# A graph kernel's first spline stage: two four-knot products weighted ahead of TensorE, in place of one eight-knot product weighted behind it

## The diff under test

The basis weight of the last axis is put on the rows before the product. VectorE multiplies each row by both sides of the last axis, so that 64 features become 128 (side 0, side 1), and TensorE transposes that for both groups of a pair. The weights lie in wb once with the knot of side 0 on partitions 0 to 63 and that of side 1 on partitions 64 to 127, in an order by the last axis, and eight loads bring them there in place of two. One product over 128 partitions then gives 4x64 columns for a group; TensorE reads the weights in place at a register's address (eight values loaded for four pairs). ScalarE's four weight copies are gone and its copy of the turned rows is twice as wide. VectorE multiplies 4x64 columns for each group by the four products of the other two axes, and adds in two steps. The eight-wide table of basis weights is not computed any more.

```diff
+            for g in range(2):
+                for c in range(CELLS):
+                    sp.dma_start(wboth[g * H:(g + 1) * H, KS * KS * c:KS * KS * (c + 1), :],
+                                 knots_of[c + g]).then_inc(loaded_z, 16)
...
             def turn_rows(b):
-                pe.wait_ge(x_landed[b % XR], 16 * (b // XR) + 16)
+                pe.wait_ge(x_weighted, b + 1)
                 if b >= 2:
                     pe.wait_ge(x_copied, b - 1)
                 c = (2 + b % 2) * BANK
-                pe.transpose(PS[:, c:c + P], xrow[:, b % XR].rearrange("p u f -> p (u f)"),
-                             ident[:, :]).then_inc(x_turned, 1)
+                for u in range(2):
+                    mm = pe.transpose(PS[:, c + u * P:c + u * P + P],
+                                      xside[:, b % 2, u].rearrange("p s f -> p (s f)"), ident[:, :])
+                mm.then_inc(x_turned, 1)
...
             def knot_products(b):
+                if b % 4 == 0:
+                    cell_at[:] = nc.values_load_multi_w_load_instructions(
+                        cell_of[0:1, 2 * b:2 * b + 8], engines=(mybir.EngineType.PE,), min_val=0,
+                        max_val=KS ** 3 - KS * KS - KS - 2)[1]
                 pe.wait_ge(x_copied, b + 1)
-                pe.wait_ge(w_copied, b + 1)
                 if b >= 2:
                     pe.wait_ge(x_read, b - 1)
                 for u in range(2):
-                    c = (GSUM0 + 2 * (b % 2) + u) * BANK
-                    half = slice(u * H, (u + 1) * H)
-                    pe.matmul(PS[:, c:c + 8 * H], xT[half, b % 2, :], wcell[half, b % 2, :], start=True,
-                              stop=True).then_inc(x_mm, 1)
+                    c = (GSUM0 + b % 2) * BANK + 4 * H * u
+                    knots4 = wboth[:, bass.ds(cell_at[2 * (b % 4) + u], 2 * KS), :]
+                    pe.matmul(PS[:, c:c + 4 * H], xT[:, b % 2, u * P:(u + 1) * P],
+                              knots4.rearrange("i (a k) o -> i a (k o)", a=2)[:, :, 0:2 * H], start=True,
+                              stop=True).then_inc(x_mm, 1)
...
-            def cell_weights(b):
...
-                for u in range(2):
-                    half = slice(u * H, (u + 1) * H)
-                    for q, (off, k) in enumerate(((0, 0), (KS * KS - CELLS + 1, CELLS - 1))):
-                        cp = nc.scalar.copy(wcell[half, b % 2, 4 * H * q:4 * H * q + 4 * H].rearrange("i (a f) -> i a f", a=2),
-                                            wboth[half, bass.ds(at[u] + off, 2 * KS), :]
-                                            .rearrange("i (a k) o -> i a (k o)", a=2)[:, :, k * H:(k + 2) * H])
-                cp.then_inc(w_copied, 1)
...
-                nc.scalar.copy(xT[:, b % 2], PS[:, c:c + P]).then_inc(x_copied, 1)
+                nc.scalar.copy(xT[:, b % 2], PS[:, c:c + 2 * P]).then_inc(x_copied, 1)
...
+            def weighted_rows(b):
+                dve.wait_ge(x_landed[b % XR], 16 * (b // XR) + 16)
+                if b >= 2:
+                    dve.wait_ge(x_turned, b - 1)
+                V.tensor_tensor(xside[:, b % 2],
+                                xrow[:, b % XR].unsqueeze(2).broadcast_to([P, 2, 2, H]),
+                                ends2[:, 2 * b:2 * b + 2, :].unsqueeze(3).broadcast_to([P, 2, 2, H]),
+                                ALU.mult).then_inc(x_weighted, 1)
...
             def messages(b):
...
-                V.tensor_tensor(xprod[:, h], PS[:, c:c + 2 * BANK].rearrange("p (u c f) -> p u c f", u=2, f=H),
-                                basis2[:, 2 * b:2 * b + 2, :].unsqueeze(3).broadcast_to([P, 2, 8, H]),
+                V.tensor_tensor(xprod[:, h], PS[:, c:c + BANK].rearrange("p (u c f) -> p u c f", u=2, f=H),
+                                sides2[:, 2 * b:2 * b + 2, :].unsqueeze(3).broadcast_to([P, 2, 4, H]),
                                 ALU.mult).then_inc(x_read, 1)
                 dve.wait_ge(x_read, b + 1)
+                TT(xprod[:, h, :, 0:2, :], xprod[:, h, :, 0:2, :], xprod[:, h, :, 2:4, :], ALU.add)
                 if b >= XS:
                     dve.wait_ge(x_sent[b % XS], 32 * (b // XS))
-                V.tensor_reduce(xmsg[:, b % XS], xprod[:, h].rearrange("p u c f -> p u f c"), AX.X,
+                V.tensor_tensor(xmsg[:, b % XS], xprod[:, h, :, 0, :], xprod[:, h, :, 1, :],
                                 ALU.add).then_inc(x_msg, 1)
...
             def laced(k):
+                if k == 0:
+                    weighted_rows(0)
                 for j in range(NJ):
                     for b in LACE[k * NJ + j]:
+                        if b + 1 < NPAIR:
+                            weighted_rows(b + 1)
                         messages(b)
...
             for g in range(2):
-                TT(basis2[:, :, g:8:2], sides2, side2[g][:, :, 2:3].broadcast_to([P, G2, 4]), ALU.mult)
+                CP(ends2[:, :, g], side2[g][:, :, 2])
```

More of the change, by code:

```diff
@@ L129, in gnn_kernel @@
         basis = basis_all[:, 0:G * 8].rearrange("p (g c) -> p g c", c=8)
-        basis2 = basis_all[:].rearrange("p (g c) -> p g c", c=8)
+        ends2 = basis_all[:, 0:2 * G2].rearrange("p (g s) -> p g s", s=2)
+        sides2 = basis_all[:, 2 * G2:6 * G2].rearrange("p (g q) -> p g q", q=4)
         cdst, crow = sb("cdst", [P, G2], I32), sb("crow", [P, G2], I32)
@@ L173, in gnn_kernel @@
         assert ZT + 2 * BANK <= ZS and 2 * ZS <= U * 8 * H + 2 * N
-        xprod = arena[:, 0:4 * 8 * H].rearrange("p (h u c f) -> p h u c f", h=2, u=2, c=8)
+        xprod = arena[:, 0:2 * 8 * H].rearrange("p (h u c f) -> p h u c f", h=2, u=2, c=4)
+        xside = arena[:, 2 * 8 * H:3 * 8 * H].rearrange("p (h u s f) -> p h u s f", h=2, u=2, s=2)
+        xT = arena[:, 3 * 8 * H:4 * 8 * H].rearrange("p (h n) -> p h n", h=2)
         X0 = 4 * 8 * H
-        xT = arena[:, X0:X0 + 2 * P].rearrange("p (h n) -> p h n", h=2)
-        xmsg = arena[:, X0 + 2 * P:X0 + 2 * P + XS * 2 * H].rearrange("p (s u f) -> p s u f", s=XS, u=2)
-        X1 = X0 + 2 * P + XS * 2 * H
+        xmsg = arena[:, X0:X0 + XS * 2 * H].rearrange("p (s u f) -> p s u f", s=XS, u=2)
+        X1 = X0 + XS * 2 * H
         xrow = arena[:, X1:X1 + XR * 2 * H].rearrange("p (s u f) -> p s u f", s=XR, u=2)
@@ L188, in gnn_kernel @@
         near2 = arena[:, Y1:Y1 + G2 * 3].rearrange("p (g c) -> p g c", c=3)
-        sides2 = arena[:, Y1 + G2 * 3:Y1 + G2 * 7].rearrange("p (g q) -> p g q", q=4)
-        Y2 = Y1 + G2 * 7
+        Y2 = Y1 + G2 * 3
         hrow = arena[:, Y2:Y2 + GS * GT * H].rearrange("p (s t f) -> p s t f", s=GS, t=GT)
@@ L222, in gnn_kernel @@
         wbuf = wb[0:H, :].rearrange("i (k o) -> i k o", o=H)
-        wcell = iota16[:, BANK:BANK + 4 * 8 * H].bitcast(F32).rearrange("p (h n) -> p h n", h=2)
         wboth = wb[:].rearrange("i (k o) -> i k o", o=H)
@@ L291, in gnn_kernel @@
         x_landed = [sem(f"x_landed{n}") for n in range(XR)]
-        x_turned, x_copied = sem("x_turned"), sem("x_copied")
-        w_copied = sem("w_copied")
+        x_weighted, x_turned, x_copied = sem("x_weighted"), sem("x_turned"), sem("x_copied")
         x_mm, x_read = sem("x_mm"), sem("x_read")
@@ L428, in _ @@
             sp.wait_ge(blocks_ready, 1)
-            for u in range(2):
-                sp.dma_start(wboth[u * H:(u + 1) * H], stn2_w.rearrange("k i o -> i k o")).then_inc(loaded_z, 16)
+            knots_of = stn2_w.rearrange("(a k) i o -> k i a o", k=KS)
+            for g in range(2):
+                for c in range(CELLS):
+                    sp.dma_start(wboth[g * H:(g + 1) * H, KS * KS * c:KS * KS * (c + 1), :],
+                                 knots_of[c + g]).then_inc(loaded_z, 16)
             sp.wait_ge(h_ready, 1)
@@ L737, in turn_rows @@
                 c = (2 + b % 2) * BANK
-                pe.transpose(PS[:, c:c + P], xrow[:, b % XR].rearrange("p u f -> p (u f)"),
-                             ident[:, :]).then_inc(x_turned, 1)
+                for u in range(2):
+                    mm = pe.transpose(PS[:, c + u * P:c + u * P + P],
+                                      xside[:, b % 2, u].rearrange("p s f -> p (s f)"), ident[:, :])
+                mm.then_inc(x_turned, 1)
+            cell_at = []
             def knot_products(b):
+                if b % 4 == 0:
+                    cell_at[:] = nc.values_load_multi_w_load_instructions(
+                        cell_of[0:1, 2 * b:2 * b + 8], engines=(mybir.EngineType.PE,), min_val=0,
+                        max_val=KS ** 3 - KS * KS - KS - 2)[1]
                 pe.wait_ge(x_copied, b + 1)
-                pe.wait_ge(w_copied, b + 1)
                 if b >= 2:
@@ L756, in blocks @@
                 if k == 0:
-                    pe.wait_ge(loaded_z, 32)
+                    pe.wait_ge(loaded_z, 2 * CELLS * 16)
                     turn_rows(0)
@@ L890, in build @@
             def build():
-                pe.wait_ge(loaded_z, 48)
+                pe.wait_ge(loaded_z, 2 * CELLS * 16 + 16)
```

(19 more changed lines are left out.)

## The program it belongs to

```python
def spline_basis(pseudo):            # pseudo: [E, 3], KS = 5, S = 8 corners
    pos = pseudo * (KS - 1)
    i0 = jnp.clip(jnp.floor(pos), 0, KS - 2).astype(jnp.int32)
    frac = pos - i0
    basis = jnp.prod(jnp.where(combos[None] == 1, frac[:, None, :], 1.0 - frac[:, None, :]), axis=-1)
    idx = jnp.sum((i0[:, None, :] + combos[None]) * strides[None, None, :], axis=-1)
    return (basis, idx)

def spline_conv(x, row, col, basis, idx, W, b):
    z = jnp.einsum('ni,kio->nko', x, W).reshape(N * K, Fout)
    msg = jnp.einsum('es,eso->eo', basis, z[col[:, None] * K + idx])
    out = jax.ops.segment_sum(msg, row, num_segments=N)
    ...

h = jax.nn.elu(spline_conv(ones, row, col, basis, idx, stn1_w, stn1_b))
h = jax.nn.elu(spline_conv(h, row, col, basis, idx, stn2_w, stn2_b))     # the stage of this change
```

## Baseline

| What | before |
|---|---|
| median of the runs | 4761.95 us |
| the profiled execution, its own time | 4757.8 us |
| span of the profile | 4756.0 us |
| PE, DVE, ACT, POOL busy | 2916.1, 3144.9, 1106.5, 2616.4 us |
| uint16 casts of ScalarE (L1019) | 125, the first starts at 2110.5 us, the last at 2717.8 us |
| VectorE's multiply of a pair (L1441) | 228 x 1224 ns |
| VectorE's reduction of a pair (L1447) | 228 x 1955 ns |
| TensorE's transpose of a pair (L738), 2250 to 2450 us | 42 x 329 ns |

### Its profile

The page is one execution under the profiler, slowest core; times in us unless marked ns, Lnnn a source line. Parts: engine busy times, 40 slices in busy tenths (PEclk is TensorE's granted clock), DMA queues, the critical chain, the costliest instruction groups (busy, mean ns, idle before and its releaser), DMA issues.

```text
span 4756.0 us, 67641 instructions
## 1 busy us (share of the span) xinstructions
PE 2916.1 (61%) x15973; PEld 1949.7 (41%) x15974; DVE 3144.9 (66%) x5505; ACT 1106.5 (23%) x1871; POOL 2616.4 (55%) x2557
## 2 busy tenths in 40 slices
PE   2444086566888888866666666769844777633333
PEld 2223085455665666632222212226643555423332
DVE  7999977665666667656666687872342444466666
ACT  0000000000111111138889844430012333200000
POOL 1477878777603777733333344430017777177776
PEclk9555555777999999988999987876656887655555
DMA  4000003001223433386677697979604877533333
GB/s 162 2 4 4 3 3 53 2 2 29 71 63 79 116 115 113 114 139 177 183 188 192 179 234 181 232 175 217 154 16 147 259 252 248 169 96 95 92 96 84
DMA packets 247031, 563.60 MB, mean 119 GB/s; under 512 B 103628, under 2 KB 149071, under 8 KB 222805
## 3 DMA queue, kind: packets, MB, share of 16 engines
q1 hardware_dynamic: 116968, 429.84, 31.3%
q0 software_dynamic: 87696, 89.40, 9.5%
q10 hardware_dynamic: 42192, 42.22, 3.9%
HBM read 323.96 MB, written 237.25 MB: 118 GB/s over the span
## 4 chain that ended last, share of the span: by engine, by line
POOL 17%; issue 10%; PE 10%; DVE 6%; DMA 6%; ACT 4%; ACTq 3%; SPq 0%; DVEq 0%; POOLq 0%
POOL arena L603 9%; POOL basis L588 7%; DMA arena<-rows_h 4%; PE PS L849 3%; ACT iota L994 3%; PE PS L770 2%; ACTq L985 2%; DVE arena L1447 1%; DVE arena L1441 1%; ACTq L1001 1%; DMA tab_z<-arena 1%; PE PS L798 1%; PE PS L906 1%; PE PS L750 1%; PE PS L808 1%
## 5 line engine op out<-in xcount | busy, mean ns | idle before, releaser
L564 POOL DMA_INDIRECT msgs<-arena,crow x456 | 436.5, 957 | 654.4 <-DVE arena L1447 584.0
L713 PE MATMUL PS<-arena 128*125 x4032 | 655.6, 307 | 65.5 <-issue 26.3
L588 POOL DMA_INDIRECT basis<-tab_t,row x416 | 403.2, 969 | 497.9 <-DMA tab_t<-t 371.4
L576 POOL DMA_INDIRECT arena<-tab_h,cdst x456 | 434.3, 953 | 350.2 <-DVEq L1119 145.7
L713 PEld LDWEIGHTS PS<-arena 128*125 x4032 | 514.9, 138 | 197.2 <-issue 190.1
L603 POOL DMA_INDIRECT arena<-tab_z,row x416 | 449.7, 1081 | 216.1 <-issue 126.4
L542 POOL DMA_INDIRECT rows_dram<-acc,early x392 | 445.2, 1136 | 199.1 <-issue 123.3
L551 POOL DMA_INDIRECT rows_cell<-wide,early x392 | 426.3, 1088 | 123.8 <-issue 123.8
L1447 DVE TENSOR_REDUCE arena<-arena 128x128 f32<-128x1024 f32 x228 | 445.8, 1955 | 7.8
L865 PE MATMUL PS<-wb 128*125 128x32 f32 x832 | 195.7, 398 | 391.0 <-DVEq L1634 391.0
L770 PE MATMUL PS<-arena,cur 125*32 125x448 f32 (+1 forms) x2268 | 312.3, 610 | 200.1 <-ACT arena L1019 156.9
(11 more groups left out here) (267 smaller groups left out, 4911.7 us busy)
## 6 DMA issues: line engine op xcount, KB each, us to landing
tab_z<-arena SPq DMA_DIRECT2D x100, 1120.0 KB
arena<-adjw SPq DMA_DIRECT2D x37, 1367.2 KB
hT<-adj SPq DMA_DIRECT2D x63, 683.6 KB
wide<-adj SPq DMA_DIRECT2D x62, 683.6 KB
adjw<-acc SPq DMA_DIRECT2D x125, 273.4 KB
wide<-adjw SPq DMA_DIRECT2D x19, 1367.2 KB
hT<-adjw SPq DMA_DIRECT2D x19, 1367.2 KB
adj<-acc SPq DMA_DIRECT2D x125, 136.7 KB
```

The source lines that it names most:

```text
L564: nc.gpsimd.indirect_dma_start(out=msgs, out_offset=bass.IndirectOffsetOnAxis(ap=crow[:, 2 * b + u:2 * b + u + 1], axis=0), in_=xmsg[:, b ...
L576: nc.gpsimd.indirect_dma_start(out=hrow[:, n % GS, t, :], out_offset=None, in_=tab_h, in_offset=bass.IndirectOffsetOnAxis(ap=cdst[:, g:g + ...
L588: nc.gpsimd.indirect_dma_start(out=trow[:, g, :], out_offset=None, in_=tab_t, in_offset=bass.IndirectOffsetOnAxis(ap=row2[:, g:g + 1], axi ...
L713: mm = pe.matmul(PS[0:NP, at:at + HW], asrc[:, bass.ds(slot * (4 * LW) + l * LW, NP)], ahot[:, bass.ds(slot * (2 * HW) + n * HW, HW)], sta ...
```

## Measured

Run time went up by 2.8%.

The changed kernel takes 4899.03 us (median of four runs, 4889.42 to 4904.67) against 4762.41 us: a ratio of 1.0282, with an interval of 1.0268 to 1.0296. It is 137 us slower, where 112 us of gain were forecast.

What follows compares the result with a forecast made beforehand. In uint16 turns TensorE (3.4 us) and the DMA transfers (3.6 us) were to bound the kernel. Saving 125 x 0.85 us, 106 us, plus about 5 us from the shorter table, next to nothing in float rounds, gave 4650 us, range 4612 to 4692.

Steps and rivals of the forecast that it cites:

- the register loads "an estimated 0.2 us": TensorE, uint16 rounds: loading the cell values into registers was estimated at 0.2 us within a turn of 3.4 us.
- the chain "just fits beneath the transfers": Float rounds: product, messages, weighting of next rows and transpose take about 3.2 us a pair, 2.16 pairs a turn, under the transfers.
- ScalarE did set the pace: Uint16 rounds before the change: ScalarE's cast, weight copies and row copy fill the 4.4 us turn; TensorE waits 1.42 us.
- the products of a pair, put at 1.0 us: TensorE: four products of 256 columns for a pair take about 1.0 us in place of 1.13.
- A plain turn was put at 3.4 us for TensorE: Uint16 rounds: dense products 1.70 us, two transposes about 0.5, a pair's products about 1.0, register loads 0.2.
- The transfers' limit of 3.6 us a turn: Uint16 rounds: the DMA engines need 3.6 us for a turn's 0.89 MB at 247 GB/s, part hidden between rounds.
- The saving forecast for these rounds, 106 us: Uint16 rounds: a turn falls to 3.6 us, so 125 turns save 0.85 us each, 106 us.
- The 5 us forecast for the shorter table of weights: Ahead of the rounds: the shorter table of basis weights gains about 5 us more.
- The way to slower that was named: Slow products and register loads holding TensorE's queue: turn about 5.2 us, float chain passes transfers, about 4880 us; slower 0.03.
- products at 0.64 us each without overlap: TensorE, in the slower case: products read through a register run at their drawn 0.64 us each, not overlapping.

## Afterwards

### Why the prediction was wrong

**The main cause.** The change took 288 us of work from ScalarE and 309 us from VectorE, and the kernel became 137 us slower, 4899.03 against 4762.41 us. The cause is a load of eight values into TensorE's registers, for every fourth pair, that stands behind a wait which the same change made late. The transposes used to wait for rows that had landed long before; now they wait for rows that VectorE weights after the messages of an earlier pair. TensorE's sequencer, which works the instructions off in the order of the program, comes to the load only when that wait has ended; the load with its checks lasts 2.9 us, the products behind it stand still for 2.72 us of that, after which the granted clock falls from 1.00 to 0.52. Such a turn takes 7.5 us where its neighbours take 3.36. With the load moved by one place, ahead of the wait, and all else as changed, the kernel took 4673.75 us; with the load taken out, 4661.89 us; with the load left in place and the rows weighted one pair earlier, so that the wait was short, 4647.74 us. The same load added to the kernel before, where the wait is short and TensorE has 1.43 us of each turn to spare, cost nothing that shows (4763.75 us against 4757.74 us, ratio of the runs 0.9999, 0.9981 to 1.0018).

The stages add up. In the uint16 rounds 125 turns gained 1.08 us each (4.44 to 3.36), 135 us, and 30 loads at 4.1 us took 123 back: 12 us of gain, as measured. In the float rounds 27 loads make 111 us and the new chain 29 (the 465 us without the loads less 436 before), 140 us, against 145 measured. Taking the 57 loads out gave 237 us, 4.2 us each.

**The step that failed: the register loads "an estimated 0.2 us" a pair.** No row stood behind it. In the changed kernel a load costs 4.1 us (7.5 less 3.36), 1.0 us a pair, five times the estimate. By the rows of that turn 2.72 us are the stand; 1.7 are the slower clock (products 1.41 for 1.06 us, dense products 3.06 for 1.70 us); and 0.4 of waiting for the weighted rows goes away. The forecast had neither the length of the load, 2.9 us in a row with 2.2 of them checks, nor the wait that it stands behind. Taking the loads out shortened the uint16 rounds from 598 to 493 us and the float rounds from 581 to 465 us. No run holds the clock up and keeps the 2.72 us, so the clock's share rests on the rows alone. It isn't needed for the loss: with two values loaded for each pair the clock kept its mean of 0.93 in the uint16 rounds, and they took 619 us, the whole 4935.34 us.

**The other failed step: the chain "just fits beneath the transfers" of the float rounds.** The chain of product, messages, weighting and transpose was put at 3.2 us a pair and measured 3.33 us, at the upper clock. At 2.16 pairs a turn that is 7.2 us, and the kernel before took 7.3 us a turn (first float round, 24 turns from 2749.89 to 2924.05 us). So it fitted with nothing to spare, and it didn't keep its 3.33 us: TensorE waits up to 2.03 us in a pair, the granted clock falls to 0.50 in some of them, and then transposes, products and dense products follow each other for 5.5 us. With the loads out and the chain in, pairs followed each other in 3.7 us on the mean and a turn took 8.1 us; with the rows weighted earlier as well, 7.3 us, as before. In the stage that is 465 us against 424, and 436 before the change: the chain's own price is the smaller part. Its larger harm was to put the loads in series.

**What was right, and what of it was luck.** ScalarE did set the pace of the uint16 rounds before, and the products of a pair, put at 1.0 us, take 1.03 to 1.06. A plain turn was put at 3.4 us for TensorE and lasts 3.36, in part by luck: the sum had 0.2 us for loads, which a plain turn doesn't hold, and no wait, where TensorE waits 0.40 us for the weighted rows. The transfers' limit of 3.6 us a turn holds: with the loads out, the 493 us less the 44 us in which ScalarE waits between rounds are 3.6 us for each of 125 turns, at a DMA share of 0.90 and 229 GB/s. The saving forecast for these rounds, 106 us, took 0.85 us a turn, where 4.4 less 3.6 is 0.8 and 100 us; it came out as 117 us once the load was out. The forecast total of 4650 us lies within 24 us of all four runs in which the load is gone or hidden (4633.00 to 4673.75 us). The 5 us forecast for the shorter table of weights don't show: the first cast starts at 2107.8 to 2111.9 us in the changed kernel and its variants, and at 2110.5 us before.

**The way to slower that was named** said about 4880 us, near the measured 4899 us, with the loads holding TensorE's queue as one half of it. The other half, products at 0.64 us each without overlap, didn't happen: the four of a pair take 1.03 to 1.06 us together, as the row behind the forecast already had 1.13 us for four. It was given a chance of 0.03, on no better ground than the 0.2 us.

**What stays open.** Whether the loads could be hidden wholly, at a place still further ahead in the program, wasn't tried. Nor was the load without its checks: they are 2.2 of its 2.9 us by the rows, so an estimate for the stand without them is 0.5 us (2.72 less 2.2). What made the clock fall in one pair of the float rounds and not in the next isn't shown.

### What to carry to other kernels

A load of registers on an engine's queue costs what lies between the end of the last wait ahead of it and the work behind it: look at where it stands in the program, not at its mean, and at what it is made of, since most of it here are the checks of the values. When a change puts a new wait on a queue, read what comes behind that wait, since it used to run early and now runs in series; here one place in the program was worth 225 us. When two edits each win nearly all that both win together (237, 251 and 266 us), most of the loss is neither's alone, and the cheaper of the two brings nearly all of it back.

### What the runs showed of the hardware that was not expected

- A load into TensorE's registers with its checks lasted 2.9 us with eight values, the same at each place where it was put, and 1.1 us with two (medians); exposed behind the transposes it stopped the products for 2.72 us and for about 1.1 us. The load alone is 0.59 and 0.54 us of that, the checks are 0.28 us for each value. The Trainium skill, "DMA: Bandwidth & Descriptors", section "Latency and other measured facts", gives a floor of about 600 ns for a tensor_load; the trace agrees with eight values and lies a little below it with two. The 0.28 us for each value comes on top.
- Such a load isn't counted as busy and isn't in the timeline: there it shows only as idle time put down to "issue", 137.6 us in all ahead of the products, or to an engine that had long been done (ScalarE's copy, with two values). The view of its source line has it, with its start and duration.
- In the uint16 rounds of the changed kernel 25 stands of 2.71 to 2.90 us are seen; behind 24 of them products or dense products ran slower (up to 2.07 and 3.20 us, for 1.06 and 1.70), and in the turn shown the granted clock fell to 0.52. Behind the stands of 1.05 to 1.34 us that are shown here the dense products took 1.70 us. In the float rounds without loads the clock fell to 0.50 in pairs with stands of 2.03 us.
